# Second layer's self-attention: unread matmuls in the wait for the shift parts and in four heads of transposed scores

## The diff under test

Before `shift_T(0)`, TensorE waits until 15 of the 16 units have been reduced and issues ten matmuls (bf16, 512 columns) into bank 0. In the loop, heads 0 to 3 each end with three such matmuls into bank 7. Nothing reads either result. No other engine's program is changed.

```diff
 FILL = 3
+FILL_WAIT = 10
 FILL_UNIT = 0
 GH = 4
...
+            pe.wait_ge(m_max, UNITS0 - 1)
+            for _ in range(FILL_WAIT):
+                mm(ps[:, 0, :], vi[:, 0:P], vi[:, feat(0)], start=True, stop=True)
             shift_T(0)
             pe.wait_ge(s_stk["q1"], 16 * PARTS)
             pe.wait_ge(s_stk["k1"], 16 * PARTS)
...
                 scores_T(i, (2,))
 
+                if i < GH:
+                    for _ in range(FILL):
+                        mm(ps[:, 7, :], vi[:, 0:P], vi[:, feat(0)], start=True, stop=True)
                 if i >= GH and i % GH < 3:
                     pv1(i // GH - 1, [(0,), (1,), (2, 3)][i % GH])
```

## What the kernel has to compute

```python
def _attend(q, k, v, mask):
    scale = jax.lax.rsqrt(jnp.asarray(D_K, q.dtype))
    logits = jnp.einsum('bhqd,bhkd->bhqk', q, k) * scale
    if mask is not None:
        logits = jnp.where(mask, logits, jnp.asarray(NEG_INF, logits.dtype))
    w = jax.nn.softmax(logits.astype(jnp.float32), axis=-1).astype(q.dtype)
    return jnp.einsum('bhqk,bhkd->bhqd', w, v)
...
nx = _ln(x, ln1_scale, ln1_bias)
qkv = nx @ W_qkv
q, k, v = (_heads(qkv[..., i * D_MODEL:(i + 1) * D_MODEL], B, L) for i in range(3))
causal = jnp.tril(jnp.ones((L, L), jnp.bool_))[None, None]
ctx = _attend(q, k, v, causal)
```

## Where the time went without the edit

| what | value |
|---|---|
| median of 3 runs | 466.96 us |
| the profiled execution | 465.88 us, span 464.2 us |
| TensorE busy / VectorE busy / ScalarE busy | 348.9 / 324.1 / 248.3 us |
| chain that ended last: TensorE / VectorE | 42% / 32% |
| TensorE's wait for sample 0's shift parts (ends at 302.76 us) | 3.36 us |
| TensorE's wait for sample 1's shift parts (ends at 347.83 us) | 1.44 us, granted clock 1.00 from 345 to 350 us |

### Profiler output for the unedited kernel

The page is one execution under the profiler, slowest core; times in us unless marked ns, Lnnn a source line. Parts: engine busy times, 40 slices in busy tenths (PEclk is TensorE's granted clock), DMA queues, the critical chain, the costliest instruction groups (busy, mean ns, idle before and its releaser), DMA issues.

```text
span 464.2 us, 9135 instructions
## 1 busy us (share of the span) xinstructions
PE 348.9 (75%) x3235; PEld 219.2 (47%) x3235; DVE 324.1 (70%) x607; ACT 248.3 (53%) x562; POOL 136.5 (29%) x185
## 2 busy tenths in 40 slices
PE   3887786777778643535689769787989997788686
PEld 2344554544455532324646534344444544556564
DVE  4898999899999788899554736876570214846441
ACT  2486778788769514244243330015558884777542
POOL 4065565688567714133200430000000000000000
PEclk9898879899878755655699978979799999999999
DMA  7419430000000000000000486600000000000001
GB/s 202 121 49 274 142 93 11 0 4 0 2 1 2 0 1 0 1 0 1 0 2 1 124 169 176 128 10 1 1 2 8 1 1 2 1 1 1 1 0 47
DMA packets 16506, 18.41 MB, mean 40 GB/s; under 512 B 1404, under 2 KB 15918, under 8 KB 16174
## 3 DMA queue, kind: packets, MB, share of 16 engines
q1 hardware_dynamic: 16452, 17.89, 14.6%
q10 hardware_dynamic: 16, 0.00, 0.0%
HBM read 9.43 MB, written 3.77 MB: 28 GB/s over the span
## 4 chain that ended last, share of the span: by engine, by line
PE 42%; DVE 32%; issue 12%; ACT 8%; POOL 4%; DVEq 1%; ACTq 0%; POOLq 0%
DVE nmax L1426 7%; PE ps L1161 4%; PE ps L1146 4%; DVE nm L1599 3%; PE ps L1055 3%; PE ps L816 3%; DVE xmax L1517 3%; DVE share L1439 3%; ACT arena L581 3%; PE ps L1125 3%; PE ps L1101 2%; DVE xhat L1349 2%; DVE xsum L1527 2%; PE ps L811 2%; PE ps L1235 2%
## 5 line engine op out<-in xcount | busy, mean ns | idle before, releaser
L423 POOL TENSOR_SCALAR share<-arena,prec 128x512 f16<-128x512 f32 x128 | 89.6, 700 | 57.8 <-ACT prec L573 51.7
L581 ACT ACTIVATE arena<-ps,nmax 128x512 f32<-128x512 f32 x128 | 86.8, 684 | 31.3 <-DVE nmax L1426 31.1
L1426 DVE TENSOR_REDUCE nmax<-ps 128x2 f32<-128x1024 f32 x64 | 77.8, 1215 | 5.2 <-PE ps L909 4.8
L410 POOL TENSOR_TENSOR rstd<-vareps,neghalf 128x4 f32<-128x4 f32 x12 | 12.1, 1011 | 198.0 <-DVE vareps L1342 197.9
L909 PE MATMUL ps<-k_st,q_st 128*128 128x512 bf16 x128 | 50.4, 428 | 9.9 <-ACT arena L581 8.4
L922 PE MATMUL ps<-ident,share 128*128 128x128 f16 x512 | 45.0, 239 | 5.2 <-POOL share L423 4.9
L922 PEld LDWEIGHTS ps<-ident,share 128*128 128x128 f16 x512 | 37.7, 108 | 16.3 <-issue 7.0
L1439 DVE TENSOR_SCALAR share<-ps 128x1024 bf16<-128x1024 f16 x64 | 43.4, 679 | 2.5 <-PE ps L922 2.4
L1641 DVE TENSOR_REDUCE nm<-ps 128x128 f32 (+1 forms) x64 | 28.9, 488 | 14.7 <-PE ps L1127 14.6
L934 PE MATMUL ps<-vi,share 128*128 128x8 bf16 x512 | 23.2, 169 | 18.2 <-DVE share L1439 17.3
L703 ACT ACTIVATE arena<-ps 128x512 f32<-128x512 f32 x32 | 19.2, 599 | 28.4 <-PE ps L1148 28.2
(11 more groups left out here) (194 smaller groups left out, 698.8 us busy)
## 6 DMA issues: line engine op xcount, KB each, us to landing
q_st<-scr_q SPq DMA_DIRECT2D x6, 384.0 KB
k_st<-scr_k SPq DMA_DIRECT2D x6, 384.0 KB
k_st<-zeros SPq DMA_DIRECT2D x1, 2048.0 KB, 12.3
k_st<-zeros SPq DMA_DIRECT2D x1, 1536.0 KB, 8.0
scr_i<-q_st SPq DMA_DIRECT2D x2, 384.0 KB, 2.6
scr_k<-share SPq DMA_DIRECT2D x5, 128.0 KB, 2.4
scr_k<-arena SPq DMA_DIRECT2D x5, 128.0 KB, 6.3
x<-in_x SPq DMA_DIRECT2D x2, 256.0 KB, 3.0
```

The lines of the kernel that those rows point to most:

```text
L423: w = pool.tensor_scalar(p16[:, r, j, q, :], pexp[:, r, j, q, :], prec[:, j, q:q + 1], H16, ALU.mult, ALU.add)
L581: nc.scalar.activation(pexp[:, r, j, q, :], ps[:, 2 * j + q, :], ACT.Exp, bias=nmax[:, j, q:q + 1], accum_out=psums[:, j, q:q + 1]).then_i ...
L1426: nc.vector.tensor_reduce(nmax[:, j, :], ps[:, 2 * j:2 * j + 2, :], AX.X, ALU.max, negate=True)\
```

## A guess before measuring

The chain of waits was taken to pass through alternating TensorE and VectorE. Savings of 3.1, 1.1 and 0.3 us, together 4.5, less 0.3 us for fillers, gave 4.2 us: 463.0 us, 8 in 10 between 461.3 and 466.9.

## Measured

Faster: a run takes 1.2% less time than it did.

The changed kernel takes 461.15 us (median of 4 runs, 460.41 to 462.47); the kernel before, timed beside it, 467.26 us (465.88 to 468.25). The ratio is 0.9877, with a 95% interval of 0.9844 to 0.9909: faster by 1.2%. The profiled execution took 460.41 us, with a span of 458.7 us (before: 465.88 and 464.2 us).

The account below looks back on a forecast made before the run.

Parts of the forecast that it names:

- the second drop: Loop heads, about 323.0 to 329.9 us: full clock instead of 1.2 GHz saves 3.1 us, with VectorE's waits returning.
- The first drop: After the 3.36 us wait, about 302.5 to 309.4 us: full clock saves 1.1 us in VectorE's reductions, 0.3 in transposes.
- the transposes' 0.3 us: Transposes of the shift parts, after the 3.36 us wait: running at full clock was to save 0.3 us.
- The fillers' cost: First four heads: three unread matmuls per head push the next 128-column block by about 0.2 us, costing 0 to 0.1 us per head.
- The wait that remains: Before the transposes of the shift parts, behind the ten matmuls: about 1.1 us of waiting is left.
- two gains that could come singly: At both low-clock stretches: chances of 55% that both drops go away, 30% that one does, 15% neither.
- its worst case: Drops move to later unfilled heads; fillers at half clock cost 0.4 us each and delay the first four heads: 468.5 us.

## Afterwards

### Why the prediction was right in its mechanism and too small in its sum

**The main cause.** The change keeps TensorE at 2.4 GHz through two stretches that ran at 1.2 GHz before: some 6.8 us from about 302.5 us, after TensorE had idled 3.36 us for the shift parts, and some 6.8 us from about 323 us, after heads in which it was busy 1.92 of 2.54 us. With it the granted clock reads 1.00 in both. The section from the transposes of the shift parts to the first head fell from 10.06 to 7.30 us, and heads 4 to 7 from 13.41 to 10.29 us; no other section moved by more than 0.42 us. With the same 22 matmuls at 8 columns instead of 512 both drops came back and the kernel took 466.12 us, beside 467.27 us of the kernel before on that chip (ratio 0.9994, interval 0.9948 to 1.0040): it is the work that counts, not the added instructions or the wait ahead of them. Nor is it one lucky execution: all four runs of the changed kernel (460.41 to 462.47 us) lie under all 29 of the kernel before (463.25 to 470.02 us).

**The forecast time.** 463.0 us was forecast, 461.3 to 466.9 us as the range; 461.15 us was measured, just under its lower edge. Faster by over 0.5% was given 60%, and it came. The sum was 3.1 us for the second drop, 1.4 us for the first, less 0.3 us for the fillers: 4.2 us. The profiles give 3.12, 2.76 and 0.00 us: 5.88 us, of which 0.42 us went to a later start of the section in this execution.

**The second drop: right.** The forecast took the section as bound by TensorE at half clock, with some VectorE waits returning; 3.1 us was said, 3.12 us was measured. The size is right in part by luck: half of 6.8 us would be 3.4 us, and the 0.3 us taken off were put down to returning waits for VectorE. None returned: TensorE was idle for 0.31 us in this section before (13.41 less 13.10 us busy) and for 0.31 us after (10.29 less 9.98). The difference lies in TensorE's own busy time, which fell by 3.12 us; why not by the full half of the 6.8 us was not traced.

**The first drop: the term that was mis-sized.** The forecast said that VectorE's sixteen reductions need 16 x 0.486 = 7.8 us, and so gave back only 1.1 us of their 8.9 us, and 0.3 us from the transposes. At full clock they took 6.48 us, 0.405 us each, with the median still at 486 ns. So they gave back 2.44 us of their 8.92, not 1.1; the transposes' 0.3 us came as forecast, and together that is the 2.76 us. Consecutive reductions overlap in the records, so a median times a count is no lower bound of a stretch. The trace of the kernel before already showed it: eight of the sixteen ran there in a row in 3.37 us, by which sixteen would take 6.7 us, and VectorE had waited 1.60 us between the others, more than the 1.1 us that the forecast left for waiting. At full clock the stretch is bound by VectorE, as the forecast had it: from its first reduction to the first head it is never idle, 6.48 of the section's 7.30 us.

**The fillers' cost: right in kind.** 0 to 0.1 us per head was said, and the first four heads take 10.28 us both before and after. The blocks that the fillers push back by about 0.2 us are ready before VectorE has finished the block before them: the three reductions around that place still run without a gap, in 1.50 us instead of 1.35, and VectorE's wait behind them shrinks from 0.35 to 0.20 us.

**The wait that remains: right.** The forecast left a wait of about 1.1 us. Of the 3.36 us of idle time 1.21 us are left behind the ten matmuls, which took 2.32 us (2.2 was said), and the clock held over them, as it held before over a later wait of 1.44 us.

**What the forecast treated as separate is not.** It counted the two drops as two gains that could come singly, and named drops that move to unfilled heads only as its worst case. The ten matmuls alone do remove the first drop (its section took 7.31 us), but in the profiled execution the second drop then came in head 1 instead of head 4 and lasted 17 us; the first four heads took 13.23 instead of 10.28 us, and the gain was given back. With the ten alone the kernel took 465.96 us (ratio to before 0.9983, interval 0.9941 to 1.0026), though one of its ten executions took 460.60 us. With the three per head alone it took 464.50 us (0.9958, interval 0.9919 to 0.9997). With both it was 461.15 us (0.9877): the first gap filled alone paid nothing that the runs can show, because the clock then fell in the unfilled heads behind it.

**The Trainium skill beside the trace.** The Trainium skill, page "TensorE: Matmul & The Clock Gate", section "HAM oscillation — how this bites in real kernels", ties the lower clock to single long gaps in TensorE's work. The first drop agrees: it follows 3.36 us of idle time, or 3.13 us with the narrow matmuls. The second does not: no idle stretch in the heads before it is longer than 0.31 us. The same page of the Trainium skill says in its section "A second HAM failure mode: psum-queue depth-cycling" of a kernel that cycles through psum banks that frequent short idles between groups of matmuls make the clock fall as well. The second drop agrees with that as far as the short idles go: two waits of 0.31 us for VectorE per head came before it, and with three more matmuls per head (busy 2.39 instead of 1.92 of 2.54 us) it did not come.

**What stays open.** How long a drop lasts: the first took some 6.8 us before and some 3.4 us in the profiled execution with the three per head alone. Why in that same execution a further drop came between 435 and 445 us, behind the same short waits over which the clock held in the kernel before. And how often each drop comes: four of 25 further runs of the kernel before took 463.25 to 464.00 us, over 3 us less than their median, and none of them was profiled. The median of the changed kernel lies 6.1 us under the kernel before, the profiled spans 5.5 us apart; the interval of the ratio (4.3 to 7.3 us of 467.26) holds both.

### What to carry to other kernels

Where TensorE and another engine alternate, read the granted clock in 1 us windows beside TensorE's busy time: a drop showed up here as a section that took some 30 to 40% longer for the same instructions, and unread matmuls in gaps that another engine sets cost nothing (10.28 us for four heads with and without them). Fill every gap up to the next stretch that holds the clock by itself, with matmuls wide enough to occupy the engine (those of 8 columns changed nothing), and judge the whole: with the first gap filled alone the next drop came 10 us earlier and lasted 17 us. Take several executions, since the clock does not fall at the same places in each. For a stretch bound by VectorE, take its length from a gapless stretch of its timeline, not from the median of one instruction times the count.

### What the runs showed of the hardware that was not expected

- A drop without a long wait can also stay long: with the ten matmuls in the wait but the first four heads unfilled, TensorE was busy 3.25 of 3.52 us per head at low clock, and the clock stayed at 1.2 GHz for 17 us; it rose at 329.8 us, when TensorE had been busy without a gap since 323.3 us.
- Sixteen VectorE reductions of 128 to 512 columns, 486 ns each by the median of the records, ran in 6.48 us when nothing kept them waiting: 0.405 us each.
- The same waits did not lower the clock every time: behind TensorE's waits of 0.84, 0.53 and 1.03 us near the end it fell to 1.2 GHz in the profile with the three matmuls per head alone (0.63 on average from 435 to 440 us) and stayed at 1.00 in the kernel before.
- Ten matmuls of 512 columns occupied TensorE for 2.32 us at full clock, ten of 8 columns for 0.39 us; after the first the clock held, after the second it fell.
